# Row tiles of the normed activations transposed by VectorE out of moved blocks, instead of by TensorE

## The diff under test

Feature order: the 512 features of a normed tile are regrouped as k*4 + a instead of a*128 + k wherever they become partitions (`features`, `by_feature`, `by_tile`), in the weights' products and in the transposes that stay.

Row tiles 0 to 14: GpSimd norms the tile. ScalarE's queue moves four column blocks of the normed tile into four groups of 32 partitions of a new buffer `H_blk` (two transfers before the copy `a_hi` of the next tile, two behind it). VectorE transposes 32x32 blocks of `H_blk` back into the place of the normed tile (`h_turn`), one tile later than before, and `h_hi` and `h_lo` read SBUF. Row tile 15 is still transposed by TensorE, inside the first q group at a == 3 instead of a == 2. The block transposes of adj stand one place earlier in VectorE's order. `H_blk` lies where the bias row `bv_row` lay, so that is loaded after tile 14 is turned.

```diff
+    H_blk = at("H_blk", [P, 4, P], f32, REG_R + 10 * KB + 512)
+    def by_feature(tile):
+        return tile.rearrange("p (k a) -> p a k", a=DT)
+    def by_tile(tile):
+        return tile.rearrange("p (a k) -> p a k", a=DT)
+    def features(tile, a):
+        return by_feature(tile)[:, a]
@@ SyncE
             sp.wait_ge(lo_ready, NT // 2 * NQ)
-            sp.dma_start(bv_row[:, :], b_v.partition_broadcast(P)).then_inc(bias_in, 16)
...
+            sp.wait_ge(h_T, NT - 1)
+            sp.dma_start(bv_row[:, :], b_v.partition_broadcast(P)).then_inc(bv_in, 16)
...
             sp.wait_ge(h_T, NT)
+            sp.wait_ge(hT_lo, NT - 1)
             sp.wait_ge(cbias_ready, 1)
             adj_load(0, 0)
@@ TensorE
             def m_product(a):
-                rows = slice(a * P, (a + 1) * P)
                 for e in range(DT):
-                    last = three(Z[a][:, :], w_hi(0, e)[:, rows], w_lo(0, e)[:, rows], w_hi(1, e), w_lo(1, e),
+                    last = three(Z[a][:, :], features(w_hi(0, e), a), features(w_lo(0, e), a), w_hi(1, e), w_lo(1, e),
                                  e == 0, e == DT - 1)
             def transpose_h(m, j):
                 pe.wait_ge(norm_ready, m + 1)
-                if not isinstance(m, int) or m >= 2:
-                    pe.wait_ge(hT_lo, m - 1)
-                else:
-                    pe.wait_ge(wprod_lo, 2 * DT)
+                pe.wait_ge(wprod_lo, 2 * DT)
+                pe.wait_ge(h_T, m)
                 for a in range(DT):
-                    last = nc.tensor.transpose(Z[j][:, a * P:(a + 1) * P], normed[:, j, a * P:(a + 1) * P], ident[:, :])
+                    last = nc.tensor.transpose(Z[j][:, a * P:(a + 1) * P], features(normed[:, j, :], a), ident[:, :])
                 last.then_inc(h_T, 1)
             def phase2(m, j):
...
                 for q in range(NQ):
-                    if q == 2 and (not isinstance(m, int) or m >= 1):
-                        transpose_h(m - 1, 1 - j)
                     pe.wait_ge(lo_ready, NQ * m + RING2 + q + 1)
...
-                    last = nc.tensor.transpose(Z[a][:, e * P:(e + 1) * P], w_tile(2, e)[:, a * P:(a + 1) * P], ident[:, :])
+                    last = nc.tensor.transpose(Z[a][:, e * P:(e + 1) * P], features(w_tile(2, e), a), ident[:, :])
...
-                    if a == 2 and isinstance(g, int) and g == 0:
+                    if a == 3 and isinstance(g, int) and g == 0:
                         transpose_h(NT - 1, 1)
@@ ScalarE
+            def h_move(m, j, first):
+                if first == 0:
+                    act.wait_ge(norm_ready, m + 1)
+                    if not isinstance(m, int) or m >= 1:
+                        act.wait_ge(h_T, m)
+                for b in (first, first + 1):
+                    act.dma_start(H_blk[32 * b:32 * b + 32, :, :], normed[:, j, b * P:(b + 1) * P]).then_inc(hblk_in, 16)
             def h_hi(m, j):
                 act.wait_ge(h_T, m + 1)
-                nc.scalar.activation(HT[:, 0:DT, ds(m * P, P)], Z[j][:, :].rearrange("p (a n) -> p a n", a=DT),
+                turned = Z[j][:, :] if isinstance(m, int) and m == NT - 1 else normed[:, j, :]
+                nc.scalar.activation(HT[:, 0:DT, ds(m * P, P)], turned.rearrange("p (a n) -> p a n", a=DT),
                                      ACT.Relu).then_inc(hT_hi, 1)
             def phase2(m, j):
                 for q in range(1, NQ):
                     a_hi(m, q)
+                if not isinstance(m, int) or m >= 2:
+                    h_hi(m - 2, j)
                 if not isinstance(m, int) or m >= 1:
-                    h_hi(m - 1, 1 - j)
+                    h_move(m - 1, 1 - j, 0)
                 if not isinstance(m, int) or m < NT - 1:
                     a_hi(m + 1, 0)
+                if not isinstance(m, int) or m >= 1:
+                    h_move(m - 1, 1 - j, 2)
...
-                nc.scalar.activation(M_w[:, 0, a, :], Z[a][:, :], ACT.Copy, scale=SCALE).then_inc(wprod_hi, 1)
+                nc.scalar.activation(by_tile(M_w[:, 0, a, :]), by_feature(Z[a][:, :]), ACT.Copy, scale=SCALE).then_inc(wprod_hi, 1)
...
                     if a == 2 and isinstance(g, int) and g == 0:
+                        h_hi(NT - 2, 0)
+                    if a == 3 and isinstance(g, int) and g == 0:
                         h_hi(NT - 1, 1)
@@ VectorE
-            def norm1(m, j):
-                dve.wait_ge(rstd_ready, m + 1)
-                if not isinstance(m, int) or m >= 2:
-                    dve.wait_ge(h_T, m - 1)
-                nc.vector.tensor_scalar(normed[:, j, :], x_out[:, j, :], mv[:, 2 * j:2 * j + 1], rstd[:, j:j + 1],
-                                        ALU.subtract, ALU.mult).then_inc(norm_ready, 1)
+            def cdot(m, j):
                 dve.wait_ge(norm_ready, m + 1)
...
+            def h_turn(m, j):
+                dve.wait_ge(hblk_in, 64 * m + 64)
+                dve.wait_ge(cdot_ready, m + 1)
+                nc.vector.transpose(normed[:, j, :].rearrange("p (a i g) -> p g a i", a=DT, g=4),
+                                    H_blk[:, :, :].rearrange("p g (k a) -> p g a k", a=DT)).then_inc(h_T, 1)
...
             def phase2(m, j):
                 later = not isinstance(m, int) or m >= 1
                 more = not isinstance(m, int) or m < NT - 1
-                a_blocks(m, 2, j)
                 a_lo(m, 1)
+                a_blocks(m, 3, j)
                 if later:
                     stats1(m - 1, 1 - j)
-                a_blocks(m, 3, j)
                 a_lo(m, 2)
-                if later:
-                    norm1(m - 1, 1 - j)
                 if more:
                     a_blocks(m + 1, 0, 1 - j)
+                if not isinstance(m, int) or m >= 2:
+                    h_turn(m - 2, j)
                 a_lo(m, 3)
                 if later:
-                    h_lo(m - 1, 1 - j)
+                    cdot(m - 1, 1 - j)
+                if not isinstance(m, int) or m >= 2:
+                    h_lo(m - 2, j)
                 if more:
                     a_blocks(m + 1, 1, 1 - j)
                     a_lo(m + 1, 0)
+                    a_blocks(m + 1, 2, 1 - j)
...
             stats1(NT - 1, 1)
-            norm1(NT - 1, 1)
-            dve.wait_ge(cdot_ready, NT)
-            nc.vector.tensor_scalar(cbias[:, :], cbias[:, :], c0[:, 0:1], None, ALU.add).then_inc(cbias_ready, 1)
             def q_lo(g, tiles):
                 for a in tiles:
+                    if a == 1 and isinstance(g, int) and g == 0:
+                        cdot(NT - 1, 1)
+                        h_turn(NT - 2, 0)
                     if a == 2 and isinstance(g, int) and g == 0:
+                        h_lo(NT - 2, 0)
+                    if a == 3 and isinstance(g, int) and g == 0:
                         h_lo(NT - 1, 1)
...
+            q_lo(0, range(DT))
+            dve.wait_ge(cdot_ready, NT)
+            nc.vector.tensor_scalar(cbias[:, :], cbias[:, :], c0[:, 0:1], None, ALU.add).then_inc(cbias_ready, 1)
+            dve.wait_ge(bv_in, 16)
             for j in range(2):
                 dve.wait_ge(x1_stored[j], 16 * NT // 2)
-            q_lo(0, range(DT))
@@ GpSimd
-            with pool.Fori(0, NT // 2) as i:
-                for j in range(2):
-                    rstds(2 * i + j, j)
+            def norm1(m, j):
+                pool.wait_ge(rstd_ready, m + 1)
+                if m >= 2:
+                    pool.wait_ge(hT_lo, m - 1)
+                nc.gpsimd.tensor_scalar(normed[:, j, :], x_out[:, j, :], mv[:, 2 * j:2 * j + 1], rstd[:, j:j + 1],
+                                        ALU.subtract, ALU.mult).then_inc(norm_ready, 1)
+            for m in range(NT):
+                rstds(m, m % 2)
+                norm1(m, m % 2)
```

More of the change, by code:

```diff
@@ L198, in build @@
         h_T, hT_hi, hT_lo = sem("h_T"), sem("hT_hi"), sem("hT_lo")
+        hblk_in = sem("hblk_in")
+        bv_in = sem("bv_in")
         v_done = sem("v_done")
@@ L955, in bias_row @@
                 if (n, t) == (0, 0):
-                    dve.wait_ge(bias_in, 48)
+                    dve.wait_ge(bias_in, 32)
                     dve.wait_ge(w_in, 16 * 6)
@@ L1025, in _ @@
             for a in range(DT):
-                blk = slice(a * P, (a + 1) * P)
-                nc.vector.scalar_tensor_tensor(junk[:, blk], TB[0][:, blk], SCALE, ident[:, :], ALU.mult, ALU.mult,
+                nc.vector.scalar_tensor_tensor(junk[:, a * P:(a + 1) * P], features(TB[0][:, :], a), SCALE, ident[:, :],
+                                               ALU.mult, ALU.mult,
                                                accum_out=qbias[:, a:a + 1]).then_inc(wsmall_ready, 1)
@@ L1064, in norm1 @@
                                                accum_out=cbias[:, ds(m, 1)]).then_inc(cdot_ready, 1)
+            def h_turn(m, j):
[3 more added lines that the diff above has]
+                                    H_blk[:, :, :].rearrange("p g (k a) -> p g a k", a=DT)).then_inc(h_T, 1)
             def h_lo(m, j):
```

(8 more changed lines are left out.)

## The program it belongs to

```python
# x: 2048 x 512, adj: 2048 x 2048, float32
h = relu(layernorm(x))
A = normalise((adj + adj.T) * 0.5)        # dinv_i * (A + I)_ij * dinv_j
x = x + (adj @ A) @ h                     # first layer
h = relu(layernorm(x))                    # second layer
q, k, v = h @ Wq.T + bq, h @ Wk.T + bk, h @ Wv.T + bv
z = (q @ k.T) / sqrt(512) * adj
z = where(z == 0, -10000, z)
x = x + relu(softmax(z, axis=1) @ v)
```

## Where the time went without the edit

| | |
|---|---|
| median of 3 runs | 875.22 us (874.55 to 877.04) |
| profiled execution, its own time | 872.3 us |
| its span | 870.5 us |
| granted TensorE clock, mean | 0.996 of full |
| TensorE matmul busy | 848.5 us, 97% |
| VectorE busy | 532.2 us, 61% |
| ScalarE busy | 254.2 us, 29% |
| GpSimd busy | 51.8 us, 6% |
| transfers | 91.95 MB, 166402 packets, of which 135904 under 512 B |

### Profiler output for the unedited kernel

The page is one execution under the profiler, slowest core; times in us unless marked ns, Lnnn a source line. Parts: engine busy times, 40 slices in busy tenths (PEclk is TensorE's granted clock), DMA queues, the critical chain, the costliest instruction groups (busy, mean ns, idle before and its releaser), DMA issues.

```text
span 870.5 us, 11433 instructions
## 1 busy us (share of the span) xinstructions
PE 848.5 (97%) x3894; PEld 711.7 (82%) x3894; DVE 532.2 (61%) x1026; ACT 254.2 (29%) x508; POOL 51.8 (6%) x47
## 2 busy tenths in 40 slices
PE   4899999999999999999999999999999999999998
PEld 4787888888888888888899977888888888888886
DVE  2885533345477777777545386566664766666674
ACT  1555422234232222222212122312223122312242
POOL 0665000000000000000000000000000000000000
PEclk8999999999999999999999999999999999999999
DMA  9960004000377777775200265525555455515571
GB/s 344 387 236 0 1 1 157 0 0 0 51 144 140 135 136 145 138 140 108 81 17 0 67 120 122 118 59 121 121 121 122 72 120 121 114 55 120 127 116 49
DMA packets 166402, 91.95 MB, mean 106 GB/s; under 512 B 135904, under 2 KB 136160, under 8 KB 164320
## 3 DMA queue, kind: packets, MB, share of 16 engines
q1 hardware_dynamic: 166368, 91.51, 45.7%
HBM read 66.33 MB, written 8.39 MB: 86 GB/s over the span
## 4 chain that ended last, share of the span: by engine, by line
PE 86%; DMA 4%; DVE 4%; SPq 3%; POOL 1%; issue 1%; ACT 1%; ACTq 0%; DVEq 0%; POOLq 0%
PE bank L244 28%; PE bank L246 28%; PE bank L245 28%; SPq L255 3%; DMA P_blk<-prob 2%; DMA S<-in_adj 2%; PE bank L472 1%; DVE P_T L850 1%; POOL H L1291 1%; ACT prob L756 1%; DVE S L888 0%; DVE bn L871 0%; SPq L263 0%; PE bank L398 0%; DVE prob L1134 0%
## 5 line engine op out<-in xcount | busy, mean ns | idle before, releaser
L244 PE MATMUL bank<-G_hi,ring_hi 128*128 128x512 f32 x256 | 101.9, 398 | 0.4 <-DVE G_lo L915 0.4
L244 PE MATMUL bank<-V,ring_hi 128*128 128x512 f32 x256 | 99.8, 390 | 2.5 <-DVE ring_lo L855 2.5
L244 PE MATMUL bank<-U,ring_hi 128*128 128x512 f32 x256 | 101.3, 396 | 0.2 <-DVE ring_lo L839 0.2
L246 PE MATMUL bank<-U,ring_lo 128*128 128x512 f32 x256 | 99.9, 390 | 0.0
L246 PE MATMUL bank<-G_hi,ring_lo 128*128 128x512 f32 x256 | 99.8, 390 | 0.0
L245 PE MATMUL bank<-U,ring_hi 128*128 128x512 f32 x256 | 99.7, 389 | 0.0
L245 PE MATMUL bank<-G_lo,ring_hi 128*128 128x512 f32 x256 | 99.7, 389 | 0.0
L246 PE MATMUL bank<-HT,q_T 128*128 128x512 f32 x256 | 99.6, 389 | 0.0
L245 PE MATMUL bank<-V,ring_hi 128*128 128x512 f32 x256 | 99.6, 389 | 0.0
L244 PE MATMUL bank<-HT,q_T 128*128 128x512 f32 x256 | 99.6, 389 | 0.0
L245 PE MATMUL bank<-HT,q_T 128*128 128x512 f32 x256 | 99.6, 389 | 0.0
(11 more groups left out here) (128 smaller groups left out, 1421.1 us busy)
## 6 DMA issues: line engine op xcount, KB each, us to landing
S<-in_adj SPq DMA_DIRECT2D x16, 1024.0 KB, 14.5
A_blk<-in_adj SPq DMA_DIRECT2D x64, 256.0 KB, 4.7
prob<-in_adj SPq DMA_DIRECT2D x16, 1024.0 KB, 4.8
P_blk<-prob SPq DMA_DIRECT2D x60, 256.0 KB, 6.7
H<-in_x SPq DMA_DIRECT2D x4, 1024.0 KB, 14.8
x_in<-in_x SPq DMA_DIRECT2D x16, 256.0 KB, 2.6
x_scratch<-x_out SPq DMA_DIRECT2D x16, 256.0 KB, 2.1
x_in<-x_scratch SPq DMA_DIRECT2D x16, 256.0 KB, 2.7
```

Source lines behind the costliest of these rows:

```text
L244: nc.tensor.matmul(pe_out, hi_l, hi_r, start=first, stop=False)
L246: return nc.tensor.matmul(pe_out, lo_l, hi_r, start=False, stop=last)
```

## Forecast, written ahead of the run

The prediction took TensorE, busy throughout the propagation stage, as the bound: 0.48 us less in each of 15 tiles is 7.2 us, nothing given back, so 875.2 - 7.2 = 868.0 us, range 866.3 to 873.5.

## Measured

The kernel now needs 0.8% less time.

| | before | after |
|---|---|---|
| median | 873.96 us (872.46 to 877.04, 6 runs) | 867.53 us (866.64 to 868.18, 6 runs) |
| ratio, with its 95% interval | | 0.992 (0.9909 to 0.9932) |
| span of the profiled execution | 870.5 us | 865.4 us |

Three more runs of before lowered its median from 875.22 to 873.96 us; 6.4 us are gained, 5.9 to 8.0 by the interval of the ratio.

The account below looks back on a forecast made before the run.

Parts of the forecast that it names:

- the sum: Whole kernel: 15 tiles at 0.48 us less TensorE time, 7.2 us in all, with nothing given back.
- TensorE's time for the transposes: Propagation stage: four transposes removed from TensorE in each of 15 row tiles, 0.48 us a tile, 7.2 us in all.
- TensorE sets the end and the others keep up: Propagation stage, 250 to 428 us: TensorE busy all 178 us, VectorE 129.8, ScalarE 46.0; the others keep feeding the ring.
- VectorE works 8.9, as forecast: Propagation stage: VectorE's work goes from about 8.3 us in a tile of 11.4 to 8.9 in 10.9, which fits.
- The rival, late moves or a held ScalarE: Propagation stage: late VectorE transpose and ring_lo, 0.7 us more TensorE wait in 15 tiles, +3.3, 878.5 us; slower 0.10.
- 2.8 us early, as forecast: Propagation stage: the last moved piece lands 2 to 3 us before VectorE's transpose, so no ring copy waits.
- The tail of the stage: End of the propagation stage: the last two tiles are finished inside the 11 us of the q products.
- The regrouping changes access patterns, not counts: Regrouped features: access patterns change but instruction counts don't; no time was put on it.

## Looking back

### Why the prediction was right

The forecast was 868.0 us from 875.2, a gain of 7.2 us; measured were 867.53 from 873.96, 6.4, with 5.9 to 8.0 inside the interval. The mechanism was as forecast. That the size fits so closely is in part luck: two terms that the sum lacks, 0.5 us lost and 0.4 won, nearly cancel.

**The main cause, TensorE's time for the transposes, and its size.** The prediction put 0.48 us on the four transposes of a tile, read from the starts of the matmuls around them and not from the 270 ns of each row, which would have given 15 x 4 x 0.27 = 16.2 us. The products with U fell from 181.2 to 173.5 us. Four idle transposes a tile, put back into the changed kernel, brought back 7.2 us of these 7.7, 0.48 a tile, and the kernel took 877.47 us. With the transposes left out of the kernel before and nothing in their place the products fell by the same 7.2 us, and the kernel took 866.76 us, 0.9905 of before; the changed kernel takes 0.992. So the gain is TensorE's time, and the moves, block transposes and GpSimd norm that replace the transposes cost next to nothing.

**That TensorE sets the end and the others keep up.** It held. Of a tile of 10.88 us VectorE works 8.9, as forecast, and TensorE has no wait in the stage. The timeline of one tile after the change shows how (start, us, engine, line; the block transposes of two tiles are 10.88 us apart). The `ring_lo` behind the block transpose ends at 328.24 us, and the quarter that reads it starts with the matmul at 329.23: 1.0 us to spare.

```profile
326.60 1.11 DVE L1093 STREAM_TRANSPOSE normed<-H_blk 128x512 f32<-128x512 f32 x1
...
326.70 0.63 ACT L617 ACTIVATE ring_hi<-A_T 128x512 fp32r<-128x512 f32 x1 [2.09 <-DVE A_T L862]
...
327.59 0.65 DVE L868 TENSOR_TENSOR ring_lo<-A_T,ring_hi 128x512 fp32r<-128x512 f32 x1
...
328.50 1.21 ACTq L733 DMA_DIRECT2D H_blk<-normed  x2
...
329.23 0.39 PE L258 MATMUL bank<-U,ring_hi 128*128 128x512 f32 x1
...
329.91 0.63 ACT L617 ACTIVATE ring_hi<-A_T 128x512 fp32r<-128x512 f32 x1 [1.44 <-PE bank L260]
...
329.92 1.21 ACTq L733 DMA_DIRECT2D H_blk<-normed  x2
...
330.57 0.69 DVE L868 TENSOR_TENSOR ring_lo<-A_T,ring_hi 128x512 fp32r<-128x512 f32 x1
...
331.95 0.39 PE L258 MATMUL bank<-U,ring_hi 128*128 128x512 f32 x1
...
337.48 1.10 DVE L1093 STREAM_TRANSPOSE normed<-H_blk 128x512 f32<-128x512 f32 x1
```

**The rival, late moves or a held ScalarE.** The prediction feared that the moves land late, or that issuing them holds ScalarE, so that TensorE waits for the ring. It didn't come about, but half of it is in this timeline. An issue took 0.62 us in the median, not 0.55, and the two issues of together 1.21 us hold ScalarE: the next `ring_hi` starts at 329.91 us, although the quarter that used its buffer had ended at 329.39 (a matmul start at 329.00, 0.39 long). Half a microsecond is lost, and the ring of two absorbs it: its `ring_lo` ends at 331.26 us, 0.7 before its quarter starts at 331.95. The last two moves are issued by 331.1 us and land by 335.8 even with the slowest landing seen, 4.7 us, while VectorE turns them at 337.48; by the median of 3.6 they are 2.8 us early, as forecast. That the norm is on GpSimd isn't needed either: with it back on VectorE the kernel took 867.99 us, and the stage was unchanged.

**The tail of the stage.** The last two tiles were to be finished inside the q products for free, and they were: from the first product of q to the first of v 11.4 us, 11.3 before.

**What the sum missed.** "The regrouping changes access patterns, not counts" is true and still has a price. The strided weight loads of the 48 weights' products take 310 ns instead of 188, more than the step of 227 ns that hides them, and the stretch grows from 11.8 to 12.3 us. The features regrouped alone show the same 12.3. That is 0.5 us given back. The other way, the block transposes of adj, moved one place earlier in VectorE's order, save 0.4 us: before, the ring copy for the second quarter of the first tile came late behind such a block transpose, and TensorE took 0.89 us for two steps of 0.45. The prediction has neither term.

**What is noise.** The traces differ by 5.1 us, less than the medians, because stage 3, which the change doesn't touch, was 1.8 us longer in the trace of after. The trace of before is the odd one: from the first to the last product with V it has 356.0 us, the five others have 357.4 to 359.1, and two of these, with the transposes left out and with the features regrouped alone, have stage 3 as it was before. TensorE's wait for the first softmax blocks there was 2.5 us before and 4.0 after, but 3.7 and 4.7 in the same two. So it is not an effect of the change. What makes these waits differ from run to run, no run here shows. A part of the scatter goes with the clock: of the last 12 runs of the kernel before, the seven with a mean granted clock of 0.996 took 872.54 to 875.13 us, the five with 0.994 took 875.32 to 876.86. In three of the six traces the granted clock fell to half of full once in stage 3, after TensorE had waited. In the trace with the norm back on VectorE nine steps there took 3.65 us (536.00 to 539.65) instead of 2.04, so 1.6 us were lost. The row gives the stretch, the busy times of the engines and then the clock, 0.53; below it are the first and the last of these starts:

```profile
536.00:538.00 2.00, 2.00 (x6) 1.54 (x5) 1.56 (x4) 0.00 (x0) 0.00 (x0) 0.53 1.08 127
```

```profile
536.00 0.52 PE L258 MATMUL bank<-V,ring_hi 128*128 128x512 f32 x1
...
539.65 0.40 PE L258 MATMUL bank<-V,ring_hi 128*128 128x512 f32 x1
```

The Trainium skill, "VectorE: DVE Perf Modes", section "Rules for kernel authors", advises TensorE for a 128x128 transpose when PSUM will do as its destination. In this case the measurement decides otherwise: TensorE had no idle time in the stage and VectorE had over a quarter, so a longer way through transfers and a block transpose of 1.1 us won 0.48 us a tile.

### What to carry to other kernels

On an engine that is never idle, price an instruction by how far it pushes its neighbours' starts, not by its own duration: here 0.48 us for four transposes whose durations add up to 1.08. A detour over engines and queues that have room can be much longer than what it replaces, provided that its last step is checked against the moment when the next ring copy is due. Copies that feed the limiting engine should stand ahead of work that is needed later: one block transpose ahead of one ring copy cost 0.4 us here. Before regrouping columns so that a later block transpose fits, count the weight loads that become strided, and compare each with the matmul step that hides it.

### What the runs showed of the hardware

- A weight load of 128 columns with a step of 16 bytes took 310 ns in the split high and low parts, against 188 contiguous, and 204 to 210 against 139 in transposes. Against a matmul step of 227 ns the 310 ns showed: 0.5 us in 48 products. Between transposes the 210 ns showed a little too, 2.33 us for the hole of four instead of 2.29.
- GpSimd's power of 128 values took 0.55 us before and 0.97 after, while the one for the last tile, with VectorE idle beside it, took 0.56. In the 0.97 us cases VectorE's `ring_lo`, which reads two tiles in SBUF, runs at the start of it (336.04 to 336.73 us against 336.18); in before a block transpose stood there. It is 0.97 us too with the norm back on VectorE (14.56 us for 15), so the norm isn't what does it. The Trainium skill, "SBUF — State Buffer", section "Who interferes with whom", has VectorE and GpSimd share one pair of ports, which one of them holds for a whole instruction. The power agrees with that, as far as spans on GpSimd, which the profile gives roughly, can tell; but a `ring_lo` at 327.59 us took its usual 0.65 in the middle of GpSimd's norm (326.38 to 328.46), which doesn't. No run here isolated it, and nothing waited for either.
- TensorE's granted clock was full (1.00) in every 2 us of the products with U. In stage 3 it fell to 0.50 to 0.62 for 3 to 4 us in the traces with the transposes put back (from 521 us), with the features regrouped (from 544) and with the norm back on VectorE (from 536); a matmul step was 0.43 us then instead of 0.23. It fell within 1 us behind a wait of TensorE of 1.9 to 2.0 us each time; the changed kernel has a wait of 2.0 us in stage 3 too and kept the full clock.
